# Graph layer kernel: the source-sorted scatter from one f32 matmul to three bf16 matmuls a tile

**Profiler page.** One profiled execution on the slowest core, in us unless ns is written; L12 is line 12 of the kernel. 1 busy time (PEld: TensorE's weight loads), 2 busy tenths in 40 slices (PEclk: granted clock), 3 DMA queues, 4 the chain that ended last, 5 costly groups with the idle time before them and its releaser, 6 DMA issues.

```text
span 1603.4 us, 31830 instructions
## 1 busy us (share of the span) xinstructions
PE 1200.0 (75%) x11868; PEld 1023.4 (64%) x11868; DVE 719.9 (45%) x1546; ACT 550.4 (34%) x1146; POOL 842.4 (53%) x842
## 2 busy tenths in 40 slices
PE   5575655456878888887488887888865888888886
PEld 2333333236867777777377877877854777877775
DVE  8476465254544544545323323323361244334336
ACT  1233232123444444444123333333422333333334
POOL 2777777765655554550744544554245554554540
PEclk8778787677898988998688989988977988989998
DMA  8999998876755665557255555555644555656542
GB/s 222 317 339 321 301 355 275 288 270 192 216 180 164 200 180 162 180 177 236 63 166 155 179 150 164 162 164 153 175 133 132 171 144 166 183 147 180 167 139 58
DMA packets 252724, 309.79 MB, mean 193 GB/s; under 512 B 53006, under 2 KB 169792, under 8 KB 252584
## 3 DMA queue, kind: packets, MB, share of 16 engines
q1 hardware_dynamic: 208734, 218.79, 44.8%
q0 software_dynamic: 33280, 82.06, 16.3%
q10 hardware_dynamic: 10569, 6.97, 1.8%
HBM read 200.17 MB, written 107.55 MB: 192 GB/s over the span
## 4 chain that ended last, share of the span: by engine, by line
PE 59%; issue 19%; DVE 8%; another core or an unknown queue 8%; DMA 3%; ACT 1%; SPq 0%; ACTq 0%; DVEq 0%
PE ps L1507 30%; PE ps L1522 10%; PE ps L1533 8%; PE ps L1488 6%; DMA ep_dram<-terms 3%; PE ps L1557 2%; DVE terms L1068 2%; PE ps L1542 1%; PE ps L1549 1%; DVE terms L1171 1%; PE ps L1555 1%; PE ps L1490 1%; DVE hot_stage L1086 1%; ACT region L708 0%
## 5 line engine op out<-in xcount | busy, mean ns | idle before, releaser
L634 POOL DMA_INDIRECT rows<-table_dram,src_i x416 | 402.7, 968 | 434.7 <-DVE terms L1171 257.1
L1164 DVE TENSOR_TENSOR terms<-ps,terms 128x512 f32<-128x512 f32 x156 | 107.8, 691 | 657.1 <-PE ps L1507 356.2
L1507 PE MATMUL ps<-xs,early_words 125*128 125x128 bf16 x2720 | 288.2, 229 | 71.8 <-issue 61.3
L1507 PE MATMUL ps<-xs,region 125*128 125x128 bf16 x2584 | 268.8, 229 | 60.6 <-issue 60.0
L634 POOL DMA_INDIRECT rows<-x_dram,src_i x208 | 211.0, 1015 | 174.7 <-DVE terms L1171 121.4
L1507 PEld LDWEIGHTS ps<-xs,early_words 125*128 125x128 fp8e4 x2720 | 230.6, 103 | 94.8 <-issue 83.6
L1507 PE MATMUL ps<-xr,early_words 125*128 125x128 bf16 x1360 | 262.8, 229 | 34.2 <-issue 34.0
L1488 PE MATMUL ps<-wf,attr_x 64*128 64x384 f32 x416 | 195.8, 623 | 119.6 <-issue 62.4
L651 POOL DMA_INDIRECT srt_dram<-region,pos_i x208 | 226.6, 1089 | 109.0 <-issue 63.0
L1507 PEld LDWEIGHTS ps<-xs,region 125*128 125x128 fp8e4 x2584 | 218.1, 102 | 72.8 <-issue 72.6
L1507 PE MATMUL ps<-xr,region 125*128 125x128 bf16 x1292 | 247.6, 228 | 20.6 <-issue 20.5
(11 more groups left out here) (129 smaller groups left out, 1319.0 us busy)
## 6 DMA issues: line engine op xcount, KB each, us to landing
ep_dram<-terms SPq DMA_DIRECT2D x52, 768.0 KB
terms<-srt_dram SPq DMA_DIRECT2D x156, 256.0 KB
terms<-ep_dram SPq DMA_DIRECT2D x156, 256.0 KB
early_words<-hotrow_dram SPq DMA_DIRECT2D x156, 104.0 KB
attr_x<-attr_dram SPq DMA_DIRECT2D x52, 256.0 KB
region<-kept_dram SPq DMA_DIRECT2D x13, 576.0 KB
early_words<-kept_dram SPq DMA_DIRECT2D x13, 576.0 KB
region<-kept_dram SPq DMA_DIRECT2D x13, 560.0 KB
```

The lines of the kernel that those rows point to most:

```text
L634: pool.indirect_dma_start(rows[:, q, t * FEAT:(t + 1) * FEAT], None, source, bass.IndirectOffsetOnAxis(ap=src_i[:, c:c + 1], axis=0),).the ...
L1164: nc.vector.tensor_tensor(terms[:, q, :], bank(q), terms[:, q, :], ALU.add).then_inc(s_added, 1)
L1507: ins = nc.tensor.matmul(bank(q)[:, c:c + FEAT], hot_g[v % 2][0:SLICE, h, at:at + P], x_part(part, FIRST[t] + k), start=k == 0 and part == ...
```

**Starting point.**

| | before |
|---|---|
| median of three runs | 1605.3 us (1597.95 to 1616.03) |
| profiled execution, its own time | 1605.3 us |
| its span | 1603.4 us |
| granted clock of TensorE, mean | 0.855 |
| busy: PE / PEld / DVE / ACT / POOL | 75% / 64% / 45% / 34% / 53% |
| chain that ended last | PE 59%, issue 19%, DVE 8% |

**Computes.**

```python
for k in range(3):
    e = edge_vector @ edge_W[k] + edge_b[k]            # 53125 x 64 -> 53125 x 128
    msg = relu(x[src] + e)
    agg = segment_sum(msg, dst, num_segments=3125)
    z = (1.0 + eps[k]) * x + agg
    h = relu(batch_norm(z @ W1[k] + b1[k]))
    x = relu(layer_norm(h @ W2[k] + b2[k], ln_g, ln_b))
return layernorm(x_in + x)
```

**Change tried.**

`hot_s` is bf16 instead of f32. VectorE cuts each relu'd "s" quad into three bf16 parts: the upper halves of the f32 words, the upper halves of what remains after the first part is subtracted, and the upper halves of what remains after the second. TensorE uses the three parts, each read at a stride of two bf16 elements, as stationary operands of three matmuls into the same PSUM window. The two remainders lie in memory that is free at that time and alternate between two buffers. A wait of ScalarE for `s_relu` in `last_hots` is dropped.

```diff
-        hot_s = sb("hot_s", [P, 2, QUAD * SORT_WINDOW])
+        hot_s = sb("hot_s", [P, 2, QUAD * SORT_WINDOW], bf16)
...
+        last_s = later[:, 0:2 * QUAD * FEAT].rearrange("p (h e) -> p h e", h=2)
...
+        rest_s = attr_x[:, 0:2, :]
...
+        s_rest = sem("s_rest")
+        s_parts = sem("s_parts")
...
             def last_hots(j, h):
...
-                act.wait_ge(s_relu, (j - 1) * BLOCK_QUADS + 2 * h + 1)
...
+            def parts(l, j, q):
+
+                at = quad(l, j, q)
+                whole, left, last = terms[:, q, :], rest_s[:, q % 2, :], last_s[:, q % 2, :]
+                n = QUAD * FEAT
+                dve.wait_ge(s_relu, at + 1)
+                dve.wait_ge(s_done, at + (BLOCK_QUADS - 1))
+                nc.vector.tensor_tensor(left, whole, high(whole, n), ALU.subtract).then_inc(s_rest, 1)
+                dve.wait_ge(s_rest, at + 1)
+                nc.vector.tensor_tensor(last, left, high(left, n), ALU.subtract).then_inc(s_parts, 1)
...
                 def turn(q):
+                    parts(l, j, q)
                     if q < BLOCK_QUADS - 1:
                         add_s(l, j, q + 1)
                         add_p(l, j, q + 1)
...
             def scatter_s(l, j, q, col):
 
                 v = l * BODIES + j
+                whole, left, last = terms[:, q, :], rest_s[:, q % 2, :], last_s[:, q % 2, :]
                 pe.wait_ge(hs_ready, v * BLOCK_QUADS + q + 1)
-                pe.wait_ge(s_relu, v * BLOCK_QUADS + q + 1)
+                pe.wait_ge(s_parts, v * BLOCK_QUADS + q + 1)
                 for t in range(QUAD):
-                    ins = nc.tensor.matmul(ps[:, bass.ds(col, SORT_WINDOW)], terms[:, q, t * FEAT:(t + 1) * FEAT],
-                                           hot_s[:, q % 2, t * SORT_WINDOW:(t + 1) * SORT_WINDOW], start=False, stop=False,
-                                           skip_group_check=True)
+                    for part in (high(whole, QUAD * FEAT), high(left, QUAD * FEAT), high(last, QUAD * FEAT)):
+                        ins = nc.tensor.matmul(ps[:, bass.ds(col, SORT_WINDOW)], part[:, t * FEAT:(t + 1) * FEAT],
+                                               hot_s[:, q % 2, t * SORT_WINDOW:(t + 1) * SORT_WINDOW], start=False, stop=False, skip_group_check=True)
                 ins.then_inc(s_done, 1)
```

**After the run.** The kernel now needs 1.0% more time.

| | before | after |
|---|---|---|
| median of 20 runs each | 1600.82 us | 1620.96 us |
| ratio, 95% interval | | 1.0101 (1.0079 to 1.0124) |
| profiled execution, its own time | 1605.3 us | 1622.57 us |
| its span | 1603.4 us | 1620.8 us |
| granted clock, mean | 0.855 | 0.848 |

The kernel became 1.0% slower, about 16 us. The two medians of 20 runs differ by 20 us; the ratio is taken over all fast runs of both kernels, which are more. The scatter itself did what was forecast. These are rows of the page of the kernel after; first the instruction queue (packets, MB, share of 16 engines), then the chain that ended last, then two of the three equal groups that answer to the one of the earlier trace rows. Queue 8 had 100 packets before.

What follows compares the result with a forecast made beforehand. TensorE was taken to set the time in the layers (chain 59% PE, 19% issue). From 1605 us, 48 off for the shorter scatter and 20 given back for late instructions and less hiding made 1577 us, range 1550 to 1620.

Steps and rivals of the forecast that it cites:

- The scatter gets shorter: Scatter by hot_s on TensorE: 12 bf16 matmuls take 0.77 us a quad instead of 0.99, about 48 us less.
- The counter-case of the forecast: Scatter by hot_s: strided bf16 weights load at 0.105 us, 12 take 1.26 us; about 1662 us; slower by over 1% 0.18.
- What TensorE saves, the kernel saves: In the layers: TensorE sets the time (chain 59% PE, 19% issue), so the scatter's 48 us come off the kernel.
- Instructions that arrive late give back 20 us: TensorE in the layers: four to eight more instructions a quad cost 15 us of issue; with less hidden, 20 us.
- VectorE's remainders lie off the path: VectorE in the layers: two added 128x512 operations a quad, 215 us in all, are off the path.
- The slack inside a layer: VectorE in the layers: idle 458.1 us before 99 sums, 4.6 us a quad, while the change adds only 1.4.

**Why the prediction was wrong.**

The forecast was 1577 us, 28 us under the 1605 us then known; the kernel became slower, by 16 us by the ratio and 20 by the medians (1600.82 to 1620.96). The main cause is that matmul time taken away from TensorE hardly shortened this kernel, because the granted clock fell as matmul time became less: 38 us of matmuls left out, with nothing put in their place, gave 3 us. What the change added on top then made the kernel slower. Taken step by step:

**The scatter gets shorter: right in kind, too large by a third.** Twelve bf16 matmuls with weights read at a stride of two were put at 0.77 us a quad, in place of eight f32 passes that take 0.99; they take 0.76 us. The counter-case of the forecast, that strided weights load too slowly to hide, did not occur. At the full clock that is 35 us less over the layers (152 to 117 us). The 48 us of the forecast came from busy times, which hold the overlap of records and stretches at the half clock.

**What TensorE saves, the kernel saves: this step failed, and it is the main cause why the gain is missing.** The forecast read 59% PE in the chain as "TensorE sets the time" and counted matmul time in full. With one of the four f32 matmuls of each quad left out, which takes away 38 us of the same kind, the kernel took 1600.59 us against 1603.69, a ratio of 0.9981 (0.9951 to 1.0012). The table shows where the time goes. Layers, from the first to the last scatter by `hot_s`, are the sum of three terms, estimated from one trace each and good to some 10 us: matmul time at the full clock, what the half clock adds to it, and gaps between matmuls. Half-clock time is how long the clock stands at 0.5 in the layers. The granted clock is that of the whole kernel, the mean of all its runs.

| kernel | matmul time, us | added by the half clock, us | gaps, us | layers, us | half-clock time, us | granted clock, all runs | ratio to before |
|---|---|---|---|---|---|---|---|
| before | 793 | 96 | 328 | 1216.8 | 294 | 0.857 | 1 |
| f32 scatter, remainders made and not used | 793 | 102 | 329 | 1223.1 | 304 | 0.849 | 1.0074 |
| the change | 758 | 111 | 359 | 1228.6 | 321 | 0.842 | 1.0101 |
| twelve bf16 matmuls, no remainders | 758 | 128 | 332 | 1218.5 | 335 | 0.840 | 1.0066 |
| f32 scatter of three of four tiles | 755 | 127 | 321 | 1203.1 | 345 | 0.838 | 0.9981 |
| four bf16 matmuls, remainders made | 680 | 163 | 356 | 1199.5 | 440 | 0.801 | 0.9947 |
| four bf16 matmuls, no remainders | 680 | 182 | 345 | 1206.7 | 463 | 0.804 | 0.9968 |

Going from 793 to 755 us of f32 matmuls, the half clock takes 31 of the 38 us back, and gaps do not grow. The layers of that trace are 13.7 us shorter, and 9.6 us of it are lost ahead of them and behind them, so one trace prices the 38 us no better than the medians do. With the twelve bf16 matmuls alone the half clock takes 32 of the 35 us back; in the change itself it takes 15, and gaps take 31. From 793 to 680 it takes back 67 to 86 of the 113 us, and gaps take another 17 to 28. The clock differs over all runs and not only in the traces: with a tile left out it was 0.834 to 0.850 in 12 runs, in the kernel before 0.847 to 0.869 in 48. That the time itself is set elsewhere and the clock fell for want of work would show as longer gaps, and with a tile left out they are 321 us against 328.

How the clock falls shows in part in the trace. Four stretches of the kernel after (from and to, us; the length; then busy us and count of PE, PEld, DVE, ACT and POOL; then granted clock, DMA share and GB/s):

```profile
1048.00:1058.00 10.00, 9.09 (x118) 8.17 (x115) 2.74 (x4) 2.71 (x6) 5.85 (x7) 1.00 0.61 196
1058.80:1065.40 6.60, 2.89 (x27) 1.44 (x24) 4.22 (x14) 1.79 (x4) 3.87 (x4) 0.94 0.34 88
1065.50:1067.90 2.40, 2.40 (x24) 2.40 (x25) 0.00 (x0) 1.45 (x4) 0.00 (x0) 0.50 0.56 155
1068.20:1073.00 4.80, 4.80 (x75) 4.79 (x73) 4.29 (x10) 2.61 (x6) 2.52 (x3) 1.00 0.92 272
```

TensorE is 91% busy at the full clock; then it is busy for 2.89 of 6.6 us, with gaps inside a gather; then the clock is at 0.50, the lower of its two levels (1.2 GHz), and 24 matmuls take 2.4 us, 0.1 us each; then it is at 2.4 GHz again, at 0.064 us each. The Trainium skill, page "TensorE: Matmul & The Clock Gate", section "HAM oscillation — how this bites in real kernels", says that a wait in which the array stands idle puts it back to the lower clock, so that the matmuls after it start cold. The trace agrees in the order of events, 0.50 right behind a slack stretch, but the array was not idle in that stretch as a whole, it was 44% busy. Such runs of gaps stand in the kernel before as well. Why less matmul time makes the half clock last longer was not tried, and more time on TensorE does not always raise the clock: with four one-column matmuls more a quad, which made the scatter 2.04 us long, it was 0.849 as a mean.

**Instructions that arrive late give back 20 us: near in size by luck, not shown in kind.** The stalls were put down to instructions that arrive late and taken to grow with the number of instructions. The queue that feeds TensorE did grow from 100 to 105 packets. The Trainium skill, page "Runtime: NRT & Kernel Launch", section "Instruction fetch mechanics", says that code comes in blocks of 16 KiB, 256 instructions, and that crossing into one is mostly hidden. The trace agrees on the blocks, since 1,248 more records on TensorE (matmuls and weight loads) are 4.9 blocks of 256. By the trace the long runs of gaps also stand at no fixed distance from a fetch: in the kernel after, 3, 15, 68, 105, 152, 158, 183, 185 and 190 instructions behind the last one, for the nine longest runs between 900 and 1130 us. And with four bf16 matmuls a quad, 624 matmul records fewer than before, the gaps were 345 to 356 us, more than the 328 of before. What was shown is only that the form of the matmuls costs: twelve short ones took 1615.15 us where three f32 ones, of equal matmul time (758 and 755 us), took 1600.59. That is a ratio of 1.0066 against 0.9981, some 14 us, give or take 8. The waits ahead of the two scatters were 82.9 us with the twelve and 41.0 with the three, those ahead of the gather 139.6 and 185.3. Why short matmuls cost more was not tried.

**VectorE's remainders lie off the path: not quite.** With the f32 scatter left as it was and only the remainders made, the kernel took 1617.04 us against 1604.25, a ratio of 1.0074 (1.0041 to 1.0107). The slack inside a layer was read rightly: VectorE still waits 306 us ahead of 98 of its sums (700 to 1500 us), and TensorE waited only three times for remainders, 4.1 us in all. Two things were missed. The forecast took the scatter of two quads before, whose buffer the remainders reuse, as long over; VectorE waited for its signal in 13 places, 32 us in all, because it came 4.3 to 15.5 us behind the record of the scatter's last matmul. And at the end of each layer the node work stands behind the remainders on VectorE, so it starts 0.9 us later; the three ends take 3.8 us more than before. Beside the twelve matmuls the remainders cost about 6 us, give or take 7 (1.0101 against 1.0066), and with four matmuls a quad nothing could be measured (1598.96 us with them, 1600.29 without). What of the 12 us beside the f32 scatter lies in those waits was not shown.

The steps put one behind the other are: about 3 us gained instead of 48 from 35 to 38 us less matmul time; 14 us lost to twelve short matmuls in place of f32 passes; about 6 us lost to the remainders. That these give 17 us where 16 were measured is no check, as each is the difference of two ratios in one row of kernels that ends at the change.

**What to carry to other kernels.**

A share of the chain is not a price. Before trading one engine's work for another's, take the same amount of work away with nothing put in its place and time that: here one line (three tiles instead of four) would have said that 38 us of matmuls are worth 3, and 8 at most. Where a profile shows the granted clock of TensorE well under 1 inside a stage with many gaps, as 0.88 to 0.90 in these layers with 328 us of gaps, don't count matmul time saved there in full until such a run has priced it. And work put on an idle engine has to be looked for at the ends of stages, where other work of that engine stands behind it, and in the waits for buffers that it brings along.

**What the runs showed of the hardware that was not expected.**

A matmul's signal can come long after its record, as in the 13 waits above. In the kernel after, the last scatter by `hot_s` before a run of gaps starts at 1057.46 us and the last pass by `hot_p` at about 1058.3 us; ScalarE, which waits for them to refill both one-hot buffers, starts at 1061.94 and 1065.50 us (start us, us, instruction, idle before it):

```profile
1061.94 0.68 ACT L732 ACTIVATE hot_s<-early_words 128x576 bf16<-128x576 fp8e4 x1 [0.32 <-remote]
1065.50 0.42 ACT L734 ACTIVATE hot_p<-early_words 128x256 f32<-128x256 fp8e4 x1 [2.88 <-remote]
```

The trace has the two signals at 1061.83 and 1065.40 us, 4.4 and 7.1 us behind the start of the last matmul. After the scatter by `hot_p` one quad earlier the signal came 0.29 us behind it, and after the scatter by `hot_s` one quad later 0.24 us. The 7 us end with the run of gaps, about where the clock falls. The gaps in such a run last about 0.7 us each, with one to three matmuls between them, in the middle of a gather that waits for nothing. What starts them stays open.

A bf16 matmul of one row and one column set ahead of each f32 matmul of 128 rows doubled the time of the scatter, from 0.99 to 2.04 us a quad, and the kernel's time rose by 5.6%. Which of the differences between the two matmuls costs this was not tried.
